# x on all 128 partitions in one load, its addition in one operation, additions to the sums dealt out in halves

### Which function is being tuned?

```python
# x: (8192, 64) f32; adj: (8192, 8192) f32 of 0 and 1; weight: (64, 64); bias: (64,)
support = x @ weight
mask = (adj != 0)
rank = cumsum(mask, axis=1); deg = rank[:, -1:]
k = minimum(deg, 100); pos = rank - (deg - k)
w = mask * where(pos > 0, 0.5 ** (k - pos), 0.0)   # the last neighbour of a row weighs 1, the one before 1/2, ...
out = layernorm(x + w @ support + bias, eps=1e-5)   # over the 64 features
```

### Which lines change?

x is loaded by one transfer onto 128 partitions, a feature on two neighbouring ones (the first and the second 4096 rows), instead of four transfers onto 64 partitions each. The weights lie on alternate partitions to match, and the matmuls that make the support take two blocks at once over 128 partitions (32 in place of 128). The sums' halves lie in alternate rows; x, with the bias added on GpSimd, is added to the sums by one operation of VectorE, and ScalarE's copy of half of the sums goes. The mask is compared in two operations, HI with an addend; ScalarE evicts HI's counts without a bias. From the sixth step of a slab on the additions to the sums are issued in halves of 512 between the counts.

```diff
-    OWN = 128
+    OWN = MAX_NEIGH
+    FIELD = 128
...
-        x_left = sb("x_left", [P, CHAINS, LEFT], fp32)
-        w_sb = sb("w_sb", [P, D], fp32)
-        largest = sb("largest", [P, PIECES], fp32)
+        x_left = sb("x_left", [P, PARTS, CHAINS, LEFT], fp32)
+        w_twice = sb("w_twice", [P, D], fp32)
...
-        support = sb("support", [P, PAIRS, 2, PARTS, D], fp16)
-        sup_left = sb("sup_left", [P, CHAINS, PARTS, D], fp16)
+        support = sb("support", [P, PAIRS, 2, D, PARTS], fp16)
+        sup_left = sb("sup_left", [P, CHAINS, D, PARTS], fp16)
...
+        FOUR = PREP // PARTS
+        prep_steps = [(n, b) for m in (0, 2 * FOUR) for b in (LO, HI) for n in (m, m + FOUR)]
+
+        def place_of(n):
+            h, n = divmod(n, PAIRS // PARTS)
+            return PARTS * n + h
 
         def of_step(s, part):
-            quarter, b = prep_steps[s]
-            return support[:, quarter * PREP:(quarter + 1) * PREP, b, part, :]
+            n, b = prep_steps[s]
+            return support[:, PARTS * n:PARTS * (n + FOUR), b, :, part]
 
         def unscaled(s):
...
-            for k in X_ORDER:
-                for h in range(PARTS):
-                    sp.dma_start(x_cols[h * D:(h + 1) * D, k * PIECE:(k + 1) * PIECE],
-                                 x_columns[:, h * HALF + k * PIECE:h * HALF + (k + 1) * PIECE])\
-                      .then_inc(cols_loaded[k][h], 16)
+
+
+            sp.dma_start(w_twice[0::PARTS, :], weight).then_inc(w_loaded, 16)
+            sp.dma_start(x_cols[:, :], x_columns.rearrange("d (h n) -> (d h) n", n=HALF)).then_inc(cols_loaded, 16)
...
+            pool.memset(both_parts[:, :], 0.0).then_inc(parity_made, 1)
+            pool.wait_ge(parity_made, 1)
+            pool.affine_select(out=both_parts[:, :], in_=both_parts[:, :], compare_op=ALU.not_equal, fill=1.0,
+                               base=0, pattern=[[-PARTS, D]], channel_multiplier=1).then_inc(parity_made, 1)
...
+            def add_bias(slab):
+                pool.wait_ge(sup_summed, PREPS)
+                pool.wait_ge(scale_steps, 1)
+                pool.wait_ge(bias_loaded, 32)
+                of = x_cols[:, slab * ROWS:(slab + 1) * ROWS]
+                pool.tensor_tensor(of, of, bias_sb[:, :].broadcast_to([P, ROWS]), ALU.add).then_inc(x_biased, 1)
...
-            for h in range(2):
-                act.dma_start(w_sb[h * D:(h + 1) * D, :], weight).then_inc(w_loaded, 16)
-            for h in range(2):
-                act.dma_start(bias_sb[h * D:(h + 1) * D, :], bias.rearrange("(d a) -> d a", a=1))\
+            act.dma_start(w_twice[1::PARTS, :], weight).then_inc(w_loaded, 16)
+            for h in range(PARTS):
+                act.dma_start(bias_sb[h::PARTS, :], bias.rearrange("(d a) -> d a", a=1))\
                    .then_inc(bias_loaded, 16)
 
...
-                act.activation(wts[c][number(b, i) % WTS][:, :].bitcast(u16), count[c][:, :], ACT.Relu,
-                               bias=shift[:, 0:1], scale=float(OWN)).then_inc(wts_ready[c], 1)
+                bits = wts[c][number(b, i) % WTS][:, :].bitcast(u16)
+                if b == HI:
+                    act.activation(bits, count[c][:, :], ACT.Relu, scale=float(FIELD)).then_inc(wts_ready[c], 1)
+                else:
+                    act.activation(bits, count[c][:, :], ACT.Relu, bias=shift[:, 0:1], scale=float(FIELD))\
+                       .then_inc(wts_ready[c], 1)
 
...
-            def copy_sums(slab, c):
-
-                act.wait_ge(summed[c], slab + 1)
-                if slab == 0:
-                    act.wait_ge(bias_loaded, 32)
-                of = bias_rows(c)
-                act.activation(sums[c][of, :], acc[c][of, :], ACT.Identity, bias=bias_sb[of, 0:1],
-                               scale=scales[of, 1:2]).then_inc(sums_copied[c], 1)
...
-                dve.tensor_scalar(mask[j][:, :, c, :], ring[:, first:first + 2, :],
+                dve.tensor_scalar(mask[j][:, HI, c, :], ring[:, first + HI, :],
+                                  0.0, absent[:, 0:1], ALU.not_equal, ALU.add)
+                dve.tensor_scalar(mask[j][:, LO, c, :], ring[:, first + LO, :],
                                   0.0, None, ALU.not_equal).then_inc(mask_ready[c], 1)
...
+            def part_weights():
+                dve.wait_ge(parity_made, 2)
+                dve.tensor_reduce(parity[:, 0:1], both_parts[:, :], AX.X, ALU.max).then_inc(even_made, 1)
+                dve.wait_ge(even_made, 1)
+                dve.tensor_scalar(parity[:, 1:2], parity[:, 0:1], -1.0, 1.0, ALU.mult, ALU.add)\
+                   .then_inc(even_made, 1)
+                dve.wait_ge(w_loaded, 32)
+                dve.wait_ge(even_made, 2)
                 for h in range(PARTS):
-                    dve.wait_ge(cols_loaded[k][h], 16)
-                dve.tensor_reduce(largest[:, k:k + 1], x_cols[:, k * PIECE:(k + 1) * PIECE], AX.X, ALU.max,
-                                  apply_absolute_value=True).then_inc(scale_steps, 1)
...
+                    dve.tensor_scalar(w_parts[:, 1 - h, :], w_twice[:, :], parity[:, h:h + 1], None, ALU.mult)\
+                       .then_inc(w_parted, 1)
...
-                dve.wait_ge(scale_steps, PIECES)
-                dve.tensor_reduce(largest_row[:, 0:1], largest[:, :], AX.X, ALU.max).then_inc(largest_found, 1)
+                dve.wait_ge(cols_loaded, 16)
+                dve.tensor_reduce(largest_row[:, 0:1], x_cols[:, :], AX.X, ALU.max,
+                                  apply_absolute_value=True).then_inc(largest_found, 1)
...
+            def scale_residual():
+                dve.wait_ge(scales_made, 1)
+                dve.tensor_scalar(residual[:, :], parity[:, :], back_scale, None, ALU.mult).then_inc(residual_made, 1)
+                dve.tensor_scalar(both_parts[:, :], both_parts[:, :], down_scale, None, ALU.mult)\
+                   .then_inc(residual_made, 1)
...
-                of, column = x_of(slab, c)
+
                 dve.wait_ge(summed[c], slab + 1)
-                dve.scalar_tensor_tensor(out=sums[c][of, :], in0=acc[c][of, :], scalar=scales[of, 1:2],
-                                         in1=x_cols[of, column:column + ROWS], op0=ALU.mult, op1=ALU.add)\
-                   .then_inc(norm_steps[c], 1)
+                dve.wait_ge(x_biased, slab + 1)
+                dve.wait_ge(residual_made, 2)
+                dve.scalar_tensor_tensor(out=sums[c][:, :], in0=x_cols[:, slab * ROWS:(slab + 1) * ROWS],
+                                         scalar=residual[:, c:c + 1], in1=acc[c][:, :],
+                                         op0=ALU.mult, op1=ALU.add).then_inc(norm_steps[c], 1)
...
-            find_largest_weight()
-            for k in X_ORDER:
-                find_largest(k)
+            part_weights()
             find_scales()
+            dve.wait_ge(consts_made, CONSTS)
+            compare_upto(1)
+            take_scales()
             compare_upto(2)
             for c in CS:
                 carry(0, c)
-            take_scales()
             for s in range(SPREAD_IN):
                 lower(s)
...
-                pe.wait_ge(sums_copied[c], slab + 1)
...
+            HALF_ADDS = {(LO, 0): [(0, True, 0)], (LO, 1): [(0, True, 1), (1, True, 0)],
+                         (HI, 0): [(1, True, 1), (0, False, 0)],
+                         (HI, 1): [(0, False, 1), (1, False, 0), (1, False, 1)]}
+            STEADY = len(BACKLOG[0]) // 2
...
-                for t in range(PREP):
-                    for now in (s, s + 1):
-                        quarter, b = prep_steps[now]
-                        part, tile = divmod(N // P - 1 - 2 * (quarter * PREP + t) - b, HALF // P)
-                        part = slice(part * D, (part + 1) * D)
-                        column = tile * P + (1 if b == LO else 0)
-                        last = mm(prep_bank[now][:, t * D:(t + 1) * D], x_cols[part, column:column + P],
-                                  w_sb[part, :], start=True, stop=True)
-                        if t == PREP - 1:
-                            last.then_inc(sup_summed, 1)
+                for t in range(FOUR):
+                    column = HALF - (2 * (n + t) + b + 1) * P + (1 if b == LO else 0)
+                    now = mm(prep_bank[s][:, t * P:(t + 1) * P], x_cols[:, column:column + P],
+                             w_parts[:, :, :].rearrange("p h d -> p (h d)"), start=True, stop=True)
+                now.then_inc(sup_summed, 1)
...
+                    if n >= STEADY:
+                        for d, earlier, h in HALF_ADDS[b, c]:
+                            add_up(HI if b == LO or earlier else LO, i - 1 if b == LO or earlier else i, d, [h])
+                        continue
...
```

More of the change, by code:

```diff
@@ L72, in bass_decayed_graph_layernorm @@
     PREPS = N // P // PREP
-    PIECES = 2
-    PIECE = HALF // PIECES
-    X_ORDER = (1, 0)
     SPREAD_IN = 6
-    CONSTS = 11
+    BIAS_FIRST = 8
+    CONSTS = 12
     LEFT = 2 * PAIRS
@@ L99, in bass_decayed_graph_layernorm @@
```

(111 more changed lines are left out.)

46 lines of the change are left out of this document (19 added, 27 removed).

### What does the profiler show before the change?

How to read it: one execution, slowest core, us unless ns; L and a number is a source line. 1 busy time by engine, 2 the same in 40 slices (tenths; PEclk the granted TensorE clock), 3 DMA queues, 4 the chain that set the end, 5 groups by cost and what they waited for, 6 DMA issues and landing times.

```text
span 702.0 us, 8527 instructions
## 1 busy us (share of the span) xinstructions
PE 629.7 (90%) x2802; PEld 262.7 (37%) x2856; DVE 536.4 (76%) x709; ACT 567.6 (81%) x543; POOL 134.3 (19%) x192
## 2 busy tenths in 40 slices
PE   4698779799899999889999999979999999989994
PEld 4433223233335443333335433323334433333332
DVE  2887677678778899577877899757877899767874
ACT  0587668688898999788888899958889899978894
POOL 4111011111111223111111133101110133211111
PEclk9999999999999999999999999999999999999998
DMA  9999999999999999999999999999999999999940
GB/s 252 428 424 426 427 425 398 389 424 425 426 425 402 386 426 426 363 427 424 425 420 400 409 408 428 385 393 424 428 424 400 372 403 428 425 357 426 417 193 30
DMA packets 25867, 275.85 MB, mean 393 GB/s; under 512 B 7008, under 2 KB 7008, under 8 KB 8416
## 3 DMA queue, kind: packets, MB, share of 16 engines
q1 hardware_dynamic: 20928, 273.17, 95.1%
q0 software_dynamic: 4576, 2.11, 1.1%
q10 hardware_dynamic: 320, 0.03, 0.1%
HBM read 272.66 MB, written 2.10 MB: 391 GB/s over the span
## 4 chain that ended last, share of the span: by engine, by line
PE 48%; DMA 32%; DVE 9%; issue 5%; ACT 5%; DVEq 0%; ACTq 0%
DMA adj_ring<-in_adj_blocks 31%; PE count L717 18%; PE acc L745 16%; PE count L713 9%; ACT wts L433 4%; DVE mask L493 4%; DVE mask L512 4%; PE acc L760 2%; DMA w_sb<-in_weight 1%; PE count L795 1%; PE acc L795 1%; ACT wts_left L438 1%; PE acc L752 1%; PE count L730 0%; DVE halves L596 0%
## 5 line engine op out<-in xcount | busy, mean ns | idle before, releaser
L433 ACT ACTIVATE wts<-count,shift 128x1024 uint16<-128x1024 f32 x512 | 545.1, 1113 | 101.5 <-PE count L717 91.7
L493 DVE TENSOR_SCALAR mask<-adj_ring 128x2048 bf16<-128x2048 f32 x256 | 311.4, 1226 | 94.9 <-DMA adj_ring<-in_adj_blocks 77.1
L745 PE MATMUL acc<-wts,support 128*128 128x512 bf16 x1005 | 299.0, 383 | 1.0
L409 POOL DMA_DIRECT2D rows<-mask x128 | 100.4, 785 | 541.3 <-DVE mask L512 515.5
L512 DVE TENSOR_TENSOR mask<-mask,wts 32x1024 bf16<-32x1024 bf16 x248 | 166.7, 687 | 35.6 <-ACT wts L433 29.8
L717 PE MATMUL count<-mask,count_all 128*128 128x512 bf16 x495 | 152.6, 388 | 40.9 <-DVE mask L512 39.9
L713 PE MATMUL count<-mask,count_lo 128*128 128x512 bf16 x505 | 154.3, 386 | 4.0 <-ACT wts L433 2.5
L717 PE MATMUL count<-mask,count_hi 128*128 128x512 bf16 x501 | 152.3, 384 | 2.8 <-ACT wts L433 2.2
L745 PEld LDWEIGHTS acc<-wts,support 128*128 128x128 f16 x1024 | 101.0, 99 | 123.9 <-issue 5.7
L717 PEld LDWEIGHTS count<-mask,count_all 128*128 128x128 bf16 x512 | 47.4, 99 | 111.7 <-DVE mask L512 59.1
L713 PEld LDWEIGHTS count<-mask,count_lo 128*128 128x128 bf16 x512 | 41.0, 98 | 89.4 <-ACT wts L433 56.0
(11 more groups left out here) (80 smaller groups left out, 100.7 us busy)
## 6 DMA issues: line engine op xcount, KB each, us to landing
adj_ring<-in_adj_blocks SPq DMA_DIRECT2D x122, 2048.0 KB, 16.0
adj_ring<-in_adj_blocks SPq DMA_DIRECT2D x12, 1024.0 KB, 15.0
x_cols<-in_x_columns SPq DMA_DIRECT2D x4, 512.0 KB, 8.0
rows<-mask POOLq DMA_DIRECT2D x128, 4.0 KB, 5.8
sums<-in_adj_blocks SPq DMA_DIRECT2D x32, 64.0 KB, 14.5
out<-y POOLq DMA_DIRECT2D x6, 256.0 KB, 8.6
out<-y SPq DMA_DIRECT2D x2, 256.0 KB, 2.2
w_sb<-in_weight ACTq DMA_DIRECT2D x2, 16.0 KB, 6.5
```

What stands on the lines that cost most here:

```text
L409: pool.dma_start(rows[slab % 2][CHAINS * n:CHAINS * (n + 1), :], mask[i % MASKS][P - 1:P, HI, :, :]).then_inc(row_saved[i % MASKS], 16)
L433: act.activation(wts[c][number(b, i) % WTS][:, :].bitcast(u16), count[c][:, :], ACT.Relu, bias=shift[:, 0:1], scale=float(OWN)).then_inc(w ...
L493: dve.tensor_scalar(mask[j][:, :, c, :], ring[:, first:first + 2, :], 0.0, None, ALU.not_equal).then_inc(mask_ready[c], 1)
L745: mm(sums_of, support[:, n, b, :, :].rearrange("p s d -> p (s d)"), wts[c][e % WTS][:, h * BANK:(h + 1) * BANK], start=b == LO and n == 0, ...
```

### What were the times without the change?

| | before |
|---|---|
| median of runs | 703.02 us |
| profiled execution, its own time | 703.81 us |
| its span | 702.0 us |
| PE busy | 629.7 us, 90% |
| ACT busy | 567.6 us, 81% |
| DVE busy | 536.4 us, 76% |
| POOL busy | 134.3 us, 19% |
| HBM read, mean | 272.66 MB, 391 GB/s over the span |

### Did it help?

The edit saved 0.53% of the run time.

| | before | after |
|---|---|---|
| median of runs | 703.27 us | 699.86 us |
| profiled execution, its own time | 703.81 us | 699.33 us |
| its span | 702.0 us | 697.5 us |
| PE busy | 629.7 us | 618.2 us |
| ACT busy | 567.6 us | 531.7 us |

The ratio of after to before is 0.9947, with a 95% interval of 0.9935 to 0.9960, over eight runs of each: 3.7 us or half a per cent faster. The forecast was 698.8 us. In a repetition the same kernel took 699.99 us, ratio 0.9966 (0.9954 to 0.9978). Each ratio in this document goes against runs of the kernel before taken beside it, whose median lay between 702.37 and 703.27 us; so times of different sets are best compared by their ratios.

What follows compares the result with a forecast made beforehand. The prediction took the transfer of adj to bound the kernel; the stream's earlier start gains about 4.2 us and the other terms nothing on the path: 703.0 - 4.2 = 698.8 us, between 695.8 and 702.2.

Steps and rivals of the forecast that it cites:

- That adj's transfer bounds the kernel: Whole kernel: adj's transfer, 426 GB/s once under way, sets the time; VectorE idles for arriving adj.
- That x's 64 partitions caused the slow start: First 20 us: 64-partition transfers cause the deficit of 3.06 MB or 7.2 us; 128 partitions gain about 4.2 us.
- but that only keeps up with the ring: Start: support and scales come some 6 us sooner, which only keeps up with the ring; no gain counted.
- Sizes at the start: Start: x by about 8 us instead of 13.29, weights' load ahead costs about 0.5 us, stream gains about 4.2 us.
- That the end stays: End: the operation that adds x keeps its columns, 1.29 us; ScalarE's copy beside it was not last.
- That the split comparison costs nothing on the path: VectorE's 256 comparisons: perhaps 0.07 us more each, 18 us on an engine busy for 76%, nothing on the path.
- The prediction's way to be slower: HI comparison at half rate, 0.5 us more on each of 256, frees the ring late: about 715 us; slower 0.13.
- the halves and the missing bias change the order, not the work: TensorE and ScalarE: addition halves and HI's eviction without a bias change only the order of their work.

### Why was the prediction right in direction and close in size?

The main cause: the kernel is bound by the stream of adj, and the change lets this stream be 2.8 us further on after 60 us (395 GB/s on average in place of 375). That took two things together, x over 128 partitions and an earlier first count. The measured gain was 3.7 us (2.4 us in a repetition); 4.2 us were forecast, as a gain of the stream alone. That 3.7 came so near to 4.2 is in part luck, as the stream itself gained only 2.8.

- **That adj's transfer bounds the kernel** held. With 2 MB of unused transfers put between x and adj, and the first count only 0.6 us later, the time rose from 699.86 to 704.62 us, close to the 4.9 us that 2 MB take at 425 GB/s. That the stream runs at 426 GB/s once it is under way held only up to 60 us: from 60 to 640 us it averages 411 GB/s in the kernels before and after alike.
- **That x's 64 partitions caused the slow start** held. With only the load of x put back to four transfers of 64 partitions the kernel took 704.32 us; between 5 and 10 us it moved 210 GB/s where the changed kernel moves 364. The Trainium skill, on its page "SBUF — State Buffer" (section "Door 1: The DMA port swizzle"), gives some 218 GB/s as the most for partitions 0 to 63; the 210 GB/s of this run agree.
- **That the supports and scales come sooner, "but that only keeps up with the ring",** was the weakest step. In the changed kernel the stream did keep 424 GB/s from 30 to 60 us, but the prediction took the earlier computation as a side effect, gave it no price, and put the whole gain on the form of x's transfer. The earlier computation is a condition of the gain. The kernel before with x's one transfer alone gained nothing (702.88 us), because its first count came at 29.67 us, the ring of 8 MB was freed too late, and the stream fell to 370 GB/s between 30 and 60 us. With the scales taken sooner besides, and the first count at 27.80 us, it took 701.15 us. In the changed kernel with x 2.7 us later behind a load of adj, and no byte fewer, the time was 702.79 us. The changed kernel's first count at 24.71 us was early enough, one at 27.42 us was not. A place in the ring comes free with VectorE's comparison, and VectorE is busy for 38.8 of the 40 us from 20 to 60 us, so the first count marks from when VectorE can work the masks off; no run separates the two.
- **Sizes at the start**: x was expected at about 8 us and came at 10.24 us (9.33 us in the repetition); with x's one transfer alone, and no load of the weights ahead of it, it was there at 8.90 us, so x came 0.4 to 1.3 us later with that load ahead of it, which was put at 0.5 us. The scales were expected some 6 us sooner and came 3.4 us sooner (20.84 for 24.23 us). The stream's gain, put at 4.2 us, was 2.8 us at 60 us. The margin of the ring that the prediction counted on shrank in this execution: loads issued between 30 and 40 us land after 8.1 to 8.9 us, against 10.3 to 11.1 us before.
- **That the end stays** held: 15.0 us from the end of the last counts to the end of the span before (702.0 - 687.0), 14.8 us after (697.5 - 682.7).
- **That the split comparison costs nothing on the path** was not tried by itself, as no run put the one comparison back. It was put at 0.07 us a comparison and costs 0.25 us (1474 for 1226 ns). VectorE's busy time rose by 41 us to 83%, and it still waits 56.3 us for adj, but none of that before 60 us, while the ring decides: the share of 76% before was a mean over stages. The prediction's way to be slower, that the comparison with an addend from memory runs at half its rate, did not come: it took 753 ns, the one without an addend 721 ns.
- **That "the halves and the missing bias change the order, not the work"** held for the time and not for ScalarE: HI's eviction became 94 ns shorter (1114 to 1020 ns), 24 us in all. With the bias put back as zeros the kernel took 698.65 us and with the halves undone 700.27 us, beside 699.99 us for the change in the same set of runs. With both undone, in another set, it took 701.05 us, ratio 0.9974 for 0.9966, and the intervals overlap. What they are worth lies within the intervals of about 0.12% of these ratios either way; no run shows a part of the gain in them.

What stays open is the split of the remaining 1 us or so between the first result and the lead of the stream: the intervals don't reach that far. Of what brings the computation forward only the earlier taking of the scales was tried by itself, on top of x's one transfer (702.88 to 701.15 us); the matmuls over 128 partitions and the earlier weights were not, nor was an earlier first count without x's new transfer.

### What carries over to other kernels?

A stream that bounds a kernel is gained at its start only if the buffers behind it come free in time: look at both the rate of the first transfers and the moment at which the first buffer is released, and check in the trace that the rate holds in the stretch behind the start. Loads that land sooner there point at a queue that runs dry (7.8 us at 370 GB/s here, 10.3 to 11.1 us at 425), but the sign is not sharp: the changed kernel kept 424 GB/s at 8.1 to 8.9 us. Loads that stand ahead of such a stream should go over all 128 partitions. Busy time on an engine that waits for the stream need not show in the time: 24 us more on ScalarE did not. The 41 us added on VectorE were not tried by themselves, and a mean share hides a stage like the one here from 20 to 60 us, in which VectorE has hardly a pause.

### What did the runs show of the hardware?

- An eviction of 128x1024 from PSUM on ScalarE took 1020 ns without a bias from memory and 1111 ns with a bias of zeros. The Trainium skill, "ScalarE: Activation LUTs" (section "What ACT_TABLE_LOAD costs"), gives about 93 ns for each operand that is a column in memory; the difference here, 91 to 94 ns, agrees.
- A comparison of 128x2048 cut into two of 128x1024, one of them with an addend from memory, took 248 ns more (753 + 721 for 1226 ns).
- Sixteen matmuls of 128x128 in f32, as the trace counts them, took 1.95 us at 16.25 us and 3.02 us at 21.04 us in the kernel after. Between 22 and 24 us, in the second group, the granted clock was 0.50, the lower of the two levels (1.2 GHz); from 10 to 20 us it was 1.00, the upper (2.4 GHz). Ahead of the second group TensorE had waited 1.28 us and 0.73 us for VectorE. The clock is not all: the first 32 such matmuls, at 10.36 us, took 6.05 us, as long for each as the second group, at a granted clock of 1.00. The kernel before waited 2.37 us for the scales and stayed at 1.00, so no run shows why the clock fell.
- x's transfers counted as 94% busy at 210 GB/s: the share of busy transfer engines does not tell a slow form of transfer from a fast one, the GB/s beside it does.
